# Logits of two graph layers transposed as whole 128-column tiles, and the order of all steps laid anew

## The chip, the cores and the metric

The kernel runs on one core of a Trainium2 chip. The metric is the device time of one execution in microseconds (us); 0.2% of it is 5.8 us. TensorE (PE in the profile, its weight loads PEld), VectorE (DVE), ScalarE (ACT) and GpSimd (POOL) each take their instructions strictly in the order of the program, and wait for one another by semaphores.

## The reference

The input `x` holds 128 graphs of 128 nodes with 256 features; one 128x128 adjacency matrix `adj` (with the diagonal) serves them all. Each of four layers normalises, applies ReLU, runs a graph layer and adds the result to `x`:

```
h = relu(layernorm(x)); x = x + L0(h)   # graph attention, 4 heads of 256, then a second
                                        #   attention with one head over 1024 features, elu,
                                        #   feed-forward 256-256-256, layernorm
h = relu(layernorm(x)); x = x + L1(h)   # attention with 8 heads of 32, masked by adj
h = relu(layernorm(x)); x = x + L2(h)   # deg * (h Wi + b) + adj (h Wj)
h = relu(layernorm(x)); x = x + L3(h)   # graph attention, one head of 128; concat [out, h]
```

An attention head of L0 or L3 has the logits `e[n, m] = leaky(f1[n] + f2[m])`, masked by `adj`, then a softmax over `m` and a product with the projected features. `f1` and `f2` are one number per node and head.

## The kernel before

Every graph goes through six chains, A, B, C, D, F, E (in that order): A and B are the four heads of L0 (logits, softmax, heads' outputs, elu, projection to the second attention), C is L0's second attention and feed-forward, D and F are L1, and E is L2 and L3. The chains work on six graphs at once: in round `i` chain A is at graph `i`, B at `i-1`, up to E at `i-5`. There are 133 rounds, and all but the first and last few hold all six chains. `rounds` (line 244) writes out each engine's steps in a fixed order, the lists `PE_ORDER`, `ACT_ORDER`, `DVE_ORDER` and `POOL_ORDER` (lines 33 to 49). A name is a chain and a step, with `.0` for a first half. A step that waits holds up all later steps of its engine. The steps spoken of:

- `C_fcopy`, `E_fcopy` (POOL): the fp32 pair f1, f2 of each node is split into three bf16 parts, the columns 0 to 5 of `C_f3` and `E_f3`. `A_fcopy` does the same for four heads in `A_f3`, a tile of 128 columns with zeros beside the parts.
- `C_fT`, `E_fT`, `A_fT` (TensorE, line 917): that tile transposed through the identity; it is the weight operand, so the transposition of `C_f3` has 6 weight columns, that of `A_f3` 128. `C_fTc`, `E_fTc` (DVE): the 6 result rows copied from PSUM to `C_fT`, `E_fT`, tiles whose other rows are zero.
- `C_s`, `E_s` (TensorE, lines 973, 974): two bf16 matmuls make the logits f1[n]+f2[m] in PSUM. Then `C_leaky` (ACT), `C_max` (DVE: mask, row maximum), `C_exp` (ACT), `C_pT` (TensorE), `C_attn` (ACT), `C_o` (TensorE, line 986).
- `B_o.0`, `B_o` (TensorE, line 945): heads' outputs, eight 128-column matmul instructions each, from `attnT`, which `A_attn` (ACT) copies after the transpositions `A_pT` of the round before.
- `A_z` (DVE) normalises, `A_zT` (TensorE) transposes, `A_hT` (ACT) copies with ReLU, `A_f` (TensorE, line 875) gives the logits' parts. `A_wh_hi`, `A_wh_lo` project the heads.
- `D_q`, `D_qc`: the queries of L1 and their copy; `F_s` (TensorE, line 1034) its scores, in tiles of 32 rows; `F_pT`, `F_pTc` (ACT, line 476) the transposed probabilities and their copy; `F_rT` (line 870) transposes the reciprocals, after `F_pTc`, since it writes the same bank; `F_o` (line 1053) works in tiles of 32 columns.
- `C_ffn`, `E_ah`, `E_m`, `F_out`, `D_kv` and the four parts of `B_wh` are products of split operands, with 256 or 258 columns.

Of the kernel before, what the change touches and what calls it, by code (L numbers as in the profile page):

```python
# [8 lines left out]
BF16 = mybir.dt.bfloat16  # L9
# [21 lines left out]


PE_ORDER = """
C_fT C_s F_s B_o.0 A_zT C_pT E_ah C_o A_f B_o E_m F_pT.0 A_wh_hi A_wh_lo E_zT3 C_hT A_fT F_pT E_h C_hid D_zT A_s
B_wh.0 F_rT F_o E_fT B_wh.1 E_s C_ffn D_k.0 D_kv B_wh.2 B_wh E_pT F_out E_o D_q A_pT
""".split()
ACT_ORDER = """
C_leaky E_high C_exp C_attn A_hT E_ahhigh A_high F_exp.0 B_neg A_fc C_oexp B_exp B_neg.0 F_pTc.0 F_exp B_exp.0
A_whc_hi E_hT3 C_hTc B_high.0 A_whc_lo E_hc F_pTc C_hidc D_hT C_high D_high A_leaky B_high E_leaky F_high A_exp D_kc
E_exp E_attn B_whc D_qc A_attn  # L40
""".split()
DVE_ORDER = """
E_stats E_moments A_stats C_fTc A_moments D_stats E_z C_max A_z E_low D_moments C_recip F_max.0 E_ahlow F_max
F_sum.0 E_x3 D_z E_stats3 E_moments3 C_min B_h C_h E_z3 B_h.0 F_sum A_fTc B_low.0 F_recip F_rb F_rTc E_fTc F_on
A_max C_y C_stats E_max C_moments F_low C_g A_recip D_vc E_recip A_norm C_x1 F_x2 E_left
""".split()
POOL_ORDER = """
C_fcopy E_rstd A_rstd D_rstd E_xb A_low A_fcopy E_rstd3 C_hb C_xb E_fcopy C_low D_low B_low D_xb C_rstd E_right
""".split()


# [14 lines left out]
def gnn_stack(nc, x, adj, w_heads, a_heads, w_out, a_out, w1, b1, w2, b2, gamma, beta,  # L66
              wqT, bq, wkT, bk, wvT, bv, woT, bo, wijT, b_l2, w_l3, a_l3, out):
    GRAPHS, N, D = x.shape
    P = 128
# [10 lines left out]
    with ExitStack() as ctx:  # L80
        def sb(name, shape, dt=F32):
            return ctx.enter_context(nc.sbuf_tensor(name, shape, dt))
# [4 lines left out]
        def sem(name):  # L87
            return ctx.enter_context(nc.semaphore(name))
# [62 lines left out]
        A_z, A_hT = sb("A_z_t", [P, D]), sb("A_hT_t", [P, D])  # L151
        A_hl = high_low("A_hT", [P, D])
        A_f = sb("A_f_t", [P, 2 * H0])
        A_f3, A_frest = sb("A_f3", [P, P], BF16), sb("A_frest_t", [P, 2 * H0])
# [8 lines left out]
        B_hl = high_low("B_h", [P, HD])  # L163
        wh2 = sb("wh2", [P, D + 2])

        C_f3, C_frest, C_fT = sb("C_f3", [P, 3 * 2], BF16), sb("C_frest_t", [P, 2]), sb("C_fT_t", [P, P], BF16)
        C_l, C_aT = sb("C_l", [P, P]), sb("C_aT", [P, P])
        C_m, C_sum, C_rec = sb("C_m", [P, 1]), sb("C_sum", [P, 1]), sb("C_rec", [P, 1])
        C_e, C_h, C_hb, C_hT, C_hid = (sb(n, [P, D]) for n in ("C_e", "C_h_t", "C_hb_t", "C_hT_t", "C_hid_t"))
        C_hl = high_low("C_hid", [P, D])  # L170
        C_y, C_g = sb("C_y_t", [P, D]), sb("C_g_t", [P, D])
# [3 lines left out]
        D_z, D_hT = sb("D_z_t", [P, D]), sb("D_hT_t", [P, D])  # L175
        D_hl = high_low("D_hT", [P, D])
        D_q, D_k = sb("D_q_t", [P, D]), sb("D_k_t", [P, K, P])
        D_v = sb("D_v_t", [P, D])

        F_s = sb("F_s_t", [P, HEADS_L1, P])  # L180
        F_pT = sb("F_pT_t", [P, HEADS_L1, P])
        F_m, F_sum, F_rec = (sb(n, [P, HEADS_L1]) for n in ("F_m", "F_sum_t", "F_rec"))
        F_rb, F_rT = sb("F_rb_t", [P, D]), sb("F_rT_t", [P, D])
# [3 lines left out]
        E_z, E_hT = sb("E_z_t", [P, D]), sb("E_hT_t", [P, D])  # L187
        E_hl = high_low("E_h", [P, D])
        E_ahl = high_low("E_ah", [P, 2 * D])
        E_h = sb("E_h_t", [P, F3 + 2])  # L190
        E_f3, E_frest, E_fT = sb("E_f3", [P, 3 * 2], BF16), sb("E_frest_t", [P, 2]), sb("E_fT_t", [P, P], BF16)
        E_l, E_aT = sb("E_l", [P, P]), sb("E_aT", [P, P])
        E_m, E_sum, E_rec = sb("E_m_t", [P, 1]), sb("E_sum", [P, 1]), sb("E_rec", [P, 1])

# [17 lines left out]
        consts_built = sem("consts_built")  # L212
# [31 lines left out]
        def rounds(eng, order, steps):  # L244
# [7 lines left out]
            for i in range(GRAPHS + len(CHAINS) - 1):  # L252
# [22 lines left out]
                  (w3_w[:, :, 0:F3], w_l3.rearrange("(k p) d -> p k d", p=P))]  # L275
        loads += [(t[:, :, :], w.rearrange("(k p) d -> p k d", p=P))
                  for t, w in ((w1_w, w1), (w2_w, w2), (wq_w, wqT), (wk_w, wkT), (wv_w, wvT), (wo_w, woT), (wij_w, wijT))]
        ZEROED, BUILT = 11, 22
        DVE_SETUP = 8 + 2 * (K * H0 + KH + K)
        FIRST_LOADED = 16 * (len(first_loads) + len(first_small_loads))  # L280
        LOADED = 16 * (len(loads) + len(small_loads))
# [43 lines left out]
        def _(pool):  # L325
# [4 lines left out]
            pool.memset(minus_half[:, :], -0.5).then_inc(consts_built, 1)  # L330
            pool.memset(eps[:, :], EPS).then_inc(consts_built, 1)
            pool.memset(zeros[:, :], 0.0).then_inc(consts_built, 1)
            pool.memset(A_f3[:, :], 0.0).then_inc(consts_built, 1)
            for t in (A_f1T, C_fT, E_fT):
                pool.memset(t[:, :], 0.0).then_inc(consts_built, 1)
            pool.memset(wa_w[:, :, :], 0.0).then_inc(consts_built, 1)
# [822 lines left out]
```

## Time and profile before

| | |
|---|---|
| median of 3 runs | 2894.32 us (2891.27 to 2897.72) |
| the profiled execution | 2894.04 us, of which its span 2892.3 us |
| busy: TensorE matmuls / weight loads | 2739.9 us (95%) / 2489.8 us (86%) |
| busy: VectorE / ScalarE / GpSimd | 79% / 79% / 61% |
| chain that ended last | PE 93%, DVE 3%, issue 2%, ACT 1% |
| DMA | 44.96 MB, 14 GB/s of HBM traffic over the span |

A row of the timeline gives the start of a block of like instructions, and the time to the end of its last one. Matmuls overlap: the next block starts before the last one's recorded end. So the cost of a block on TensorE is read from its start to the start of the next block, or from its length in the chain of work, where such overlaps are taken off.

### The profile page before, as it was taken

The numbers are of one execution on the slowest core, as the hardware profiler recorded it, in microseconds if no ns is written. First come the engines' busy times: TensorE is split into PE (matmuls) and PEld (weight loads), VectorE is DVE, ScalarE is ACT, GpSimd is POOL, SyncE is SP. The second block draws the span as 40 slices with busy tenths as digits, with TensorE's granted clock in tenths as the row PEclk, the third lists the DMA queues.
The fourth block names the chain that finished last, engine by engine and source line by source line (L and its number), as shares of the span: only waits on it lengthen the run. The fifth ranks groups of instructions, "written<-read, shape, count | busy, mean of one in ns | idle before, by whom it ended". The sixth has DMA issues, their size and how long they took to land.

```text
span 2892.3 us, 74656 instructions
## 1 busy us (share of the span) xinstructions
PE 2739.9 (95%) x23809; PEld 2489.8 (86%) x23809; DVE 2289.1 (79%) x9428; ACT 2282.5 (79%) x7175; POOL 1778.2 (61%) x4510
## 2 busy tenths in 40 slices
PE   2899999999999999999999999999999999999985
PEld 2798888888888888988888988988888888888884
DVE  4688888888888888888888888888888888888874
ACT  2788888888888878878888888888888888888773
POOL 2566666666666666666666666666666666666652
PEclk9999999999999999999999999999999999999996
DMA  3000000000000000000000000000000000000000
GB/s 106 1 12 16 13 14 15 13 14 15 13 15 14 12 16 13 13 16 13 13 16 13 12 16 13 13 16 13 13 16 13 14 14 13 15 14 13 14 7 8
DMA packets 43398, 44.96 MB, mean 16 GB/s; under 512 B 4864, under 2 KB 42496, under 8 KB 42880
## 3 DMA queue, kind: packets, MB, share of 16 engines
q1 hardware_dynamic: 41280, 37.96, 4.2%
q8 instruction: 192, 3.15, 0.5%
q10 hardware_dynamic: 1728, 2.23, 0.3%
q14 instruction: 198, 1.62, 0.2%
HBM read 23.40 MB, written 16.78 MB: 14 GB/s over the span
## 4 chain that ended last, share of the span: by engine, by line
PE 93%; DVE 3%; issue 2%; ACT 1%; SPq 1%; POOL 0%; DMA 0%; DVEq 0%; POOLq 0%
PE pB L960 13%; PE pA L885 12%; PE pB L945 9%; PE pB L996 8%; PE pE L885 6%; PE pF L870 5%; PE pC L996 4%; PE pC L885 3%; PE pF L885 3%; PE pB L885 3%; PE pA L870 3%; PE pC L986 3%; PE pF L1053 3%; PE pA L1034 2%; PE pE L1072 2%; PE pE L875 2%
## 5 line engine op out<-in xcount | busy, mean ns | idle before, releaser
L576 ACT ACTIVATE F_s_t<-F_s_t,F_m 128x128 f32<-128x128 f32 x1024 | 327.6, 404 | 0.0
L960 PE MATMUL pB<-wout_high,B_h_high 128*128 128x258 f32 x1024 | 325.7, 318 | 1.5 <-POOL B_h_low L395 1.5
L960 PE MATMUL pB<-wout_high,B_h_low 128*128 128x258 f32 x1024 | 290.1, 283 | 0.0
L960 PE MATMUL pB<-wout_low,B_h_high 128*128 128x258 f32 x1024 | 289.0, 282 | 0.0
L945 PE MATMUL pB<-attnT,whs 128*128 128x128 f32 x2048 | 285.2, 282 | 0.7 <-ACT attnT L506 0.7
L945 PEld LDWEIGHTS pB<-attnT,whs 128*128 128x128 f32 x2048 | 250.3, 193 | 16.2 <-ACT attnT L506 1.1
L960 PEld LDWEIGHTS pB<-wout_high,B_h_high 128*128 128x128 f32 x1024 | 193.8, 189 | 25.4 <-issue 21.2
L885 PE MATMUL pA<-wh_high,A_hT_high 128*128 128x512 f32 x512 | 211.5, 413 | 0.0
L568 ACT ACTIVATE D_q_t<-pB,bq_c 128x128 f32<-128x128 f32 x256 | 80.1, 364 | 161.9 <-PE pB L996 161.9
L499 ACT ACTIVATE A_l<-A_l,A_m 128x128 f32<-128x128 f32 x512 | 198.2, 396 | 3.8 <-DVE A_m L701 3.8
L885 PE MATMUL pA<-wh_low,A_hT_high 128*128 128x512 f32 x512 | 200.8, 392 | 0.0
L885 PE MATMUL pA<-wh_high,A_hT_low 128*128 128x512 f32 x512 | 200.6, 392 | 0.0
L960 PEld LDWEIGHTS pB<-wout_low,B_h_high 128*128 128x128 f32 x1024 | 194.2, 190 | 3.2
L960 PEld LDWEIGHTS pB<-wout_high,B_h_low 128*128 128x128 f32 x1024 | 192.7, 188 | 0.0
L361 POOL TENSOR_TENSOR E_ve<-E_mv,eps 128x1 f32<-128x1 f32 x256 | 49.0, 191 | 223.4 <-DVE E_mv L667 223.4
L719 DVE SCALAR_TENSOR_TENSOR B_e<-B_e,pB 128x512 f32<-128x512 f32 x256 | 175.1, 684 | 9.9 <-ACT B_e L525 9.8
L786 DVE TENSOR_REDUCE F_sum_t<-F_s_t 128x4 f32<-128x512 f32 x256 | 175.2, 684 | 1.2 <-ACT F_s_t L576 1.1
L802 DVE COPY F_rT_t<-pF 128x256 f32<-128x256 f32 x128 | 54.3, 425 | 147.8 <-PE pF L870 147.8
L687 DVE TENSOR_TENSOR E_ah_low<-pE,E_ah_high 128x512 fp32r<-128x512 f32 x128 | 88.5, 691 | 103.0 <-ACT E_ah_high L476 103.0
L395 POOL TENSOR_TENSOR B_h_low<-B_e,B_h_high 128x512 fp32r<-128x512 f32 x128 | 165.1, 1290 | 4.5 <-ACT B_h_high L531 4.5
L531 ACT ACTIVATE B_h_high<-B_e 128x512 fp32r<-128x512 f32 x256 | 165.5, 647 | 0.3 <-DVE B_e L719 0.3
L476 ACT ACTIVATE F_pT_t<-pF 128x512 f32<-128x512 f32 x256 | 157.8, 616 | 8.1 <-PE pF L870 8.1
(241 smaller groups left out, 11374.2 us busy)
## 6 DMA issues: line engine op xcount, KB each, us to landing
xs<-in_x SPq DMA_DIRECT2D x128, 128.0 KB, 2.0
out_x<-xs SPq DMA_DIRECT2D x128, 128.0 KB, 1.7
a_b<-in_a_heads ACTq DMA_DIRECT2D x1, 1024.0 KB, 5.4
wh_w<-in_w_heads SPq DMA_DIRECT2D x2, 512.0 KB, 8.0
wout_w<-in_w_out SPq DMA_DIRECT2D x1, 1024.0 KB, 6.7
w_w<-in_w SPq DMA_DIRECT2D x2, 256.0 KB, 12.1
wij_w<-in_wijT SPq DMA_DIRECT2D x1, 512.0 KB, 7.2
aout_b<-in_a_out ACTq DMA_DIRECT2D x1, 256.0 KB, 12.0
```

The lines of the kernel that those rows point to most:

```text
L395: pool.tensor_tensor(hl[1][:, cols], x[:, cols], hl[0][:, cols].bitcast(F32), ALU.subtract)\
L476: act.activation(dst, src, ACT.Copy).then_inc(S[signal], 1)
L499: last = act.activation(A_l[:, h, :], A_l[:, h, :], ACT.Exp, scale=-1.0, bias=A_m[:, h:h + 1], accum_out=A_sum[:, h:h + 1])
L531: act.activation(half(B_hl[0], c), half(B_e, c), ACT.Copy).then_inc(S[name_of("B_high", c)], 1)
L576: last = act.activation(F_s[:, h, :], F_s[:, h, :], ACT.Exp, scale=-1.0, bias=F_m[:, h:h + 1])
L719: dve.scalar_tensor_tensor(out=e, in0=e, scalar=-1.0, in1=pB[:, c, :], op0=ALU.add, op1=ALU.max)\
L786: dve.tensor_reduce(total, p, AX.X, ALU.add).then_inc(S["F_sum" if c == K - 1 else "F_sum0"], 1)
L870: last = pe.transpose(dst[:, j * P:(j + 1) * P], src[:, j * P:(j + 1) * P], ident[:, :])
L885: last = pe.matmul(dst, a, b, start=(i == 0), stop=(i == len(terms) - 1))
L945: last = pe.matmul(pB[:, bank, (k % 4) * P:(k % 4 + 1) * P], whs[:, h, c * P:(c + 1) * P], attnT[:, h, :], start=True, stop=True)
L960: last = pe.matmul(pB[:, 0, 0:D + 2], a, w[:, k, :], start=(k == 0 and i == 0), stop=(k == KH - 1 and i == 2))
L996: last = pe.matmul(dst[:, c * P:(c + 1) * P], w[:, k, c * P:(c + 1) * P], hT[:, k * P:(k + 1) * P], start=(k == 0), stop=(k == K - 1))
```

## The change

`C_f3` and `E_f3` become tiles of 128 columns, set to zero once in the setup by two more GpSimd memsets; columns 0 to 5 are filled as before. `C_fT` and `E_fT` now transpose all 128 columns; the same 6 rows of the result are copied. The four lists of steps are written in another order. In TensorE's list `B_o.0` now stands between `C_fT` and `C_s`; `A_f` stands ahead of `C_o`; `A_pT` ahead of `D_q`; `C_hT` ahead of `A_wh_hi`; `C_hid` and `A_fT` ahead of `E_zT3`; `B_wh.0` and `B_wh.1` ahead of `F_pT`, `A_s` and `E_h`; `C_ffn` and `E_fT` between `F_o` and `D_k.0`, `E_s` between `D_k.0` and `D_kv`. On ACT `A_attn` stands ahead of `D_qc`, `A_hT` ahead of `C_attn`. Waits and arithmetic of each step are as they were.

```diff
--- before.py
+++ after.py
@@ -31,21 +31,21 @@
 
 
 PE_ORDER = """
-C_fT C_s F_s B_o.0 A_zT C_pT E_ah C_o A_f B_o E_m F_pT.0 A_wh_hi A_wh_lo E_zT3 C_hT A_fT F_pT E_h C_hid D_zT A_s
-B_wh.0 F_rT F_o E_fT B_wh.1 E_s C_ffn D_k.0 D_kv B_wh.2 B_wh E_pT F_out E_o D_q A_pT
+C_fT B_o.0 C_s F_s A_zT C_pT E_ah A_f C_o B_o E_m F_pT.0 C_hT A_wh_hi A_wh_lo C_hid A_fT E_zT3 B_wh.0 B_wh.1 F_pT
+A_s E_h D_zT F_rT F_o C_ffn E_fT D_k.0 E_s D_kv B_wh.2 B_wh E_pT F_out E_o A_pT D_q
 """.split()
 ACT_ORDER = """
-C_leaky E_high C_exp C_attn A_hT E_ahhigh A_high F_exp.0 B_neg A_fc C_oexp B_exp B_neg.0 F_pTc.0 F_exp B_exp.0
-A_whc_hi E_hT3 C_hTc B_high.0 A_whc_lo E_hc F_pTc C_hidc D_hT C_high D_high A_leaky B_high E_leaky F_high A_exp D_kc
-E_exp E_attn B_whc D_qc A_attn
+C_leaky E_high C_exp A_hT C_attn E_ahhigh F_exp.0 C_oexp A_high B_neg A_fc B_exp B_neg.0 C_hTc B_exp.0 F_pTc.0
+A_whc_hi B_high.0 B_high A_whc_lo F_exp E_hT3 C_hidc C_high F_pTc E_hc A_leaky D_hT D_high A_exp E_leaky F_high D_kc
+E_exp E_attn B_whc A_attn D_qc
 """.split()
 DVE_ORDER = """
-E_stats E_moments A_stats C_fTc A_moments D_stats E_z C_max A_z E_low D_moments C_recip F_max.0 E_ahlow F_max
-F_sum.0 E_x3 D_z E_stats3 E_moments3 C_min B_h C_h E_z3 B_h.0 F_sum A_fTc B_low.0 F_recip F_rb F_rTc E_fTc F_on
-A_max C_y C_stats E_max C_moments F_low C_g A_recip D_vc E_recip A_norm C_x1 F_x2 E_left
+E_stats E_moments A_stats A_moments C_fTc D_stats E_z C_max A_z E_low C_recip F_max.0 D_moments E_ahlow F_max C_min
+C_h E_x3 E_stats3 E_moments3 B_h B_h.0 E_z3 B_low.0 F_sum.0 A_fTc F_sum F_recip D_z F_rb A_max F_rTc E_fTc F_on C_y
+C_stats C_moments E_max F_low C_g A_recip D_vc E_recip A_norm C_x1 F_x2 E_left
 """.split()
 POOL_ORDER = """
-C_fcopy E_rstd A_rstd D_rstd E_xb A_low A_fcopy E_rstd3 C_hb C_xb E_fcopy C_low D_low B_low D_xb C_rstd E_right
+C_fcopy E_rstd A_rstd D_rstd E_xb A_low C_hb A_fcopy E_rstd3 B_low C_xb C_low E_fcopy D_low D_xb E_right C_rstd
 """.split()
 
 
@@ -163,7 +163,7 @@
         B_hl = high_low("B_h", [P, HD])
         wh2 = sb("wh2", [P, D + 2])
 
-        C_f3, C_frest, C_fT = sb("C_f3", [P, 3 * 2], BF16), sb("C_frest_t", [P, 2]), sb("C_fT_t", [P, P], BF16)
+        C_f3, C_frest, C_fT = sb("C_f3", [P, P], BF16), sb("C_frest_t", [P, 2]), sb("C_fT_t", [P, P], BF16)
         C_l, C_aT = sb("C_l", [P, P]), sb("C_aT", [P, P])
         C_m, C_sum, C_rec = sb("C_m", [P, 1]), sb("C_sum", [P, 1]), sb("C_rec", [P, 1])
         C_e, C_h, C_hb, C_hT, C_hid = (sb(n, [P, D]) for n in ("C_e", "C_h_t", "C_hb_t", "C_hT_t", "C_hid_t"))
@@ -188,7 +188,7 @@
         E_hl = high_low("E_h", [P, D])
         E_ahl = high_low("E_ah", [P, 2 * D])
         E_h = sb("E_h_t", [P, F3 + 2])
-        E_f3, E_frest, E_fT = sb("E_f3", [P, 3 * 2], BF16), sb("E_frest_t", [P, 2]), sb("E_fT_t", [P, P], BF16)
+        E_f3, E_frest, E_fT = sb("E_f3", [P, P], BF16), sb("E_frest_t", [P, 2]), sb("E_fT_t", [P, P], BF16)
         E_l, E_aT = sb("E_l", [P, P]), sb("E_aT", [P, P])
         E_m, E_sum, E_rec = sb("E_m_t", [P, 1]), sb("E_sum", [P, 1]), sb("E_rec", [P, 1])
 
@@ -275,7 +275,7 @@
                   (w3_w[:, :, 0:F3], w_l3.rearrange("(k p) d -> p k d", p=P))]
         loads += [(t[:, :, :], w.rearrange("(k p) d -> p k d", p=P))
                   for t, w in ((w1_w, w1), (w2_w, w2), (wq_w, wqT), (wk_w, wkT), (wv_w, wvT), (wo_w, woT), (wij_w, wijT))]
-        ZEROED, BUILT = 11, 22
+        ZEROED, BUILT = 13, 24
         DVE_SETUP = 8 + 2 * (K * H0 + KH + K)
         FIRST_LOADED = 16 * (len(first_loads) + len(first_small_loads))
         LOADED = 16 * (len(loads) + len(small_loads))
@@ -330,7 +330,8 @@
             pool.memset(minus_half[:, :], -0.5).then_inc(consts_built, 1)
             pool.memset(eps[:, :], EPS).then_inc(consts_built, 1)
             pool.memset(zeros[:, :], 0.0).then_inc(consts_built, 1)
-            pool.memset(A_f3[:, :], 0.0).then_inc(consts_built, 1)
+            for t in (A_f3, C_f3, E_f3):
+                pool.memset(t[:, :], 0.0).then_inc(consts_built, 1)
             for t in (A_f1T, C_fT, E_fT):
                 pool.memset(t[:, :], 0.0).then_inc(consts_built, 1)
             pool.memset(wa_w[:, :, :], 0.0).then_inc(consts_built, 1)
```

## Rows read from the trace of the kernel before

**Rows 1.** One round in the steady stretch (span and busy time of each engine, granted clock):
```profile
...
1513.30:1534.90 21.60, 21.18 (x188) 19.34 (x187) 17.66 (x74) 17.73 (x58) 13.82 (x36) 1.00 0.05 13
...
```

**Rows 2.** Waits: engine and tile, line, releaser, total us, times, longest:
```profile
...
PE pC L973 <- DVE C_fT_t L680: 40.4, 128, 0.5
...
PEld pC L917 <- issue: 20.7, 124, 0.2
...
```

**Rows 3.** TensorE timeline of that round (start us, us to the last end, line, tiles, count):
```profile
...
1512.77 0.60 PE L870 MATMUL pA<-ident,A_l 128*128 128x128 f32 x4
1513.30 0.22 PE L917 MATMUL pC<-ident_bf,C_f 128*6 128x128 bf16 x1
1513.82 0.23 PE L973 MATMUL pC<-pick,C_fT_t 128*128 128x128 bf16 x1 [0.31 <-DVE C_fT_t L680]
...
1514.23 0.34 PE L1034 MATMUL pA<-D_k_t,D_q_t 32*128 32x128 f32 x1
...
1514.88 1.16 PE L945 MATMUL pB<-attnT,whs 128*128 128x128 f32 x8
1515.88 0.38 PE L870 MATMUL pA<-ident,A_z_t 128*128 128x128 f32 x2
...
1516.73 0.70 PE L986 MATMUL pC<-wh,C_aT 128*128 128x256 f32 x2
...
```

**Rows 4.** Chain of work of the same round (start us, us, what):
```profile
...
1516.37 0.47 PE pE L1072 x4
1516.84 0.59 PE pC L986 x2
1517.43 0.45 PE pA L875 x4
...
1523.59 0.22 PE pC L870 x2
1523.80 0.08 PE pA L917
1523.88 0.54 PE pF L870 x4
...
1526.91 0.22 PE pF L870 x2
1527.13 0.57 PE pF L1053 x16
1527.74 0.91 PE pB L960 x6
...
```

**Rows 5.** TensorE timeline around F_o and E_fT:
```profile
...
1527.06 0.64 PE L1053 MATMUL pF<-F_pT_t,D_v_t 128*32 128x128 f32 x16
1527.52 0.22 PE L917 MATMUL pE<-ident_bf,E_f 128*6 128x128 bf16 x1
...
```

**Rows 6.** TensorE line 917, its weight loads:
```profile
...
L917 PEld LDWEIGHTS pA<-ident_bf,A_f x128: 95/96/98, 51.8 to 2776.6; 128*128 128x128 bf16 x128
...
L917 PEld LDWEIGHTS pC<-ident_bf,C_f x128: 81/81/81, 75.9 to 2808.2; 128*6 128x6 bf16 x128
...
```

**Rows 7.** ScalarE timeline of the round:
```profile
...
1514.15 0.26 ACT L492 ACTIVATE pC<-pC 128x128 f32<-128x128 f32 x1
...
1515.19 0.19 ACT L542 ACTIVATION_READ_ACCUMULATOR C_l<-C_l,C_m 128x1 f32 x1
...
1516.58 0.38 ACT L470 ACTIVATE A_hT_t<-pA 128x256 f32<-128x256 f32 x1
...
```

**Rows 8.** VectorE timeline of the round:
```profile
...
1514.55 0.29 DVE L701 CUSTOM_DVE_ANT_0 C_l<-pC,mask 128x128 f32<-128x128 f32 x1
1514.77 0.08 DVE L701 DVE_READ_ACCUMULATOR2_ANT C_m<- 128x1 f32 x1
1514.95 0.41 DVE L673 TENSOR_SCALAR A_z_t<-xs,A_mv,A_rs 128x256 f32<-128x256 f32 x1
...
```

**Rows 9.** Groups of instructions: line, tiles, count, busy us, mean ns:
```profile
...
L476 ACT ACTIVATE F_pT_t<-pF 128x512 f32<-128x512 f32 x256 | 157.8, 616 | 8.1 <-PE pF L870 8.1
...
```

## The prediction

> **What bounds the kernel now.** I read the page first, then one round by itself, then TensorE's waits, and then each engine's timeline in that round. The window of one round between two `C_fT` lasts 21.60 us, with the granted clock at 1.00 throughout and TensorE's matmuls busy for 21.18 us; the next two windows are 21.60 us as well [rows 1]. VectorE and ScalarE are busy 17.7 us each, so TensorE's queue sets the round, and what counts is what each block costs between its start and the next one's. About 124 of the 133 rounds are full. One hundredth of a microsecond in a round is therefore 1.2 us in the total, and 0.2% of the time (5.8 us, about what a measurement of this kernel can tell from no change) is 0.047 us in a round.
>
> The list of waits then shows where TensorE stands still. In all 128 graphs it waits before `C_s` for the VectorE copy `C_fTc`, 40.4 us in total, and ahead of `C_fT` its weight loads pause for "issue", 20.7 us in total, with no semaphore to explain it [rows 2]. The timeline gives both in one round [rows 3]: `A_pT` begins at 1512.77 and `C_fT` at 1513.30, 0.53 us for four transpositions that cost 0.44 (0.11 each: `A_f`, four of the same size, takes 0.45 in the chain [rows 4]); `C_fT` to `C_s` is 0.52 us.
>
> A third loss hides in the chain. `C_o` takes 0.59 us there, though its two instructions of 256 columns hold as many columns as `A_f`'s four of 128, at 0.45 [rows 4]. It was released by `C_attn` just too late to load its weights ahead: 0.15 us.
>
> **The change, part by part** (us in a round; minus is a gain).
>
> 1. *`C_fT` is wide.* The pause ahead of it comes where the tile shape changes from 128*128 to 128*6: the next block can start only 0.07 us before the recorded end of the last (1512.77 + 0.60 = 1513.37, `C_fT` at 1513.30 [rows 3]), whereas blocks of one shape overlap more. With 128 columns the shape stays, and 0.53 goes to 0.44: **-0.09**. Against this stands the longer weight load. The rows give 95 ns for 128 columns (`A_fT`) and 81 ns for six [rows 6]; `A_fT` is the same instruction as the new one, and its load lies under the matmul before it. Its price with its surroundings: `C_hT`, `A_fT` and `F_pT` take 0.22 + 0.08 + 0.54 = 0.84 us in the chain, of which six transpositions are 0.67, so 0.17 for `A_fT` [rows 4].
> The Trainium skill, "TensorE: Matmul & The Clock Gate", section "LDWEIGHTS", has the load last as many cycles of 1.2 GHz as it has columns, an estimate of 5 ns for six and 107 for 128. By it the two widened tiles would cost up to 0.2 us a round if nothing hid them; the trace doesn't agree for the narrow one (81 ns). The skill's "TensorEngine Tiling (Array Packing)", section "Key Properties", says that a change of tiling mode drains the engine; by that rule, the trace agrees with the pause.
>
> 2. *`B_o.0` between `C_fT` and `C_s`.* The result of `C_fTc` reaches TensorE 0.52 us after `C_fT` starts [rows 3]; on VectorE `A_moments` now goes ahead of it, which costs some 0.2 more. `B_o.0` (eight instructions, 0.89) covers it. `C_fT` to the next block goes from 0.52 to the 0.17 of part 1: **-0.36**. What `B_o.0` waits for, `attnT`, comes earlier too, since `A_pT` and `A_attn` now precede `D_q` and `D_qc`: from the start of `A_pT` it needs 0.60 + 0.60 + 0.08 for two hand-overs, 1.28, and `D_q`, `C_fT` and `A_pT` give 1.39 until its weights are due. `D_qc` has all of `B_o.0` before `F_s` asks for it.
>
> 3. *`A_zT` loses its cover.* This is what decides. Until now `B_o.0` stood between `F_s` and `A_zT`, and hid the way from `C_s` to `A_z`. In the new order it is behind TensorE's back before `C_s`. VectorE still has `C_max` ahead of `A_z`. From the start of `C_s`: `C_leaky` begins 0.33 later and takes 0.26 [rows 7]; `C_max` can start 0.03 after that, at 0.62 (before it stood at 0.73, behind `E_z`); `A_z` follows 0.22 behind it (the distance of the reading of the accumulator, which is where the next instruction can start), takes 0.41, and TensorE sees it 0.05 later: 1.30 [rows 8]. (Before, `A_z` waited a little for its `A_rstd` instead; in the new order that is ready 0.15 us sooner than `C_max` leaves VectorE.) TensorE needs for `C_s` and `F_s` from 1513.82 to 1514.88, 1.05 us [rows 3]. So it stands **0.25** us at `A_zT`. Bounds: 0.15 if each hand-over is as short as the shortest I see, 0.40 if `C_max` is held by `E_z` as before. The first load after a stand costs 0.06 to 0.11 (`B_o.0`: 1.00 for eight instructions of 0.11 [rows 3]), but after `F_s` it was paid already; the transposition's load is the shorter one: **-0.05**.
>
> 4. *`A_f` ahead of `C_o`.* `C_attn` has time now, so `C_o`'s 0.15 goes: **-0.15**. In its place `A_f` waits for `A_hT`: `A_zT` takes 0.38 (0.44 with the load), `A_hT` 0.38 [rows 3, 7], two hand-overs 0.09, so `A_f`'s weights can load 0.91 after `A_zT` begins. `A_zT`, `C_pT` and `E_ah` fill 0.06 + 0.22 + 0.11 + 0.47 [rows 4], and its load was due 0.11 before their end. With the load uncovered: **+0.15** (0.05 to 0.20). `C_pT` (after `C_exp`, whose accumulator is read 1.56 after `C_s` before and 1.45 now [rows 7]) and `E_ah` (after `E_low`) come due within 0.03 us of their inputs. I cost them at nothing, up to 0.10 otherwise.
>
> 5. *`E_fT` wide and elsewhere.* It sat right behind `F_o`, whose tiles are narrow too (128*32): no change of shape between them, and `E_fT` ran in the time that the change back takes anyhow. From `F_rT` to the end of `B_wh.1` the chain has 0.22 + 0.57 + 0.91 and 0.04 between, 1.74; taking off 0.22 and six times 0.12 leaves 0.80 for `F_o` and `E_fT` [rows 4]. New: `F_o` starts 0.09 late as before, its last instruction ends 0.64 after its start [rows 5], `C_ffn` can start 0.07 before that end, and pays 0.10 for its load: 0.76. Plus `E_fT` apart, 0.17: **+0.13** (0.00 if the wide one is as cheap as its 0.05 of streaming and the drain overlaps, 0.17 at most). `E_fcopy` is done in time by some 0.1.
>
> 6. *`F_rT`.* `F_pTc` now has only `A_s`, `E_h` and `D_zT` over it, 0.21 + 0.45 + 0.22 us. `F_pT` 0.60, the copy 0.62 [rows 9] and two hand-overs of 0.05 make 1.32 until `F_rT`'s load, due at 1.22 and its matmul at 1.33: **+0.05** (0 to 0.15).
>
> 7. *The rest of the orders* I followed on all four engines by the same durations. Nothing else is late: `E_ahlow`, `A_norm`, `E_exp` and `C_fcopy` come 0.1 to 0.3 ahead, `A_low` and `B_low.0` 0.4. The two memsets lie in the setup before VectorE's first input lands: 0.
>
> Sum: -0.09 - 0.36 + 0.25 - 0.05 - 0.15 + 0.15 + 0.13 + 0.05 = -0.07 us, a round of 21.53. Laying the new chain end to end gives 21.56, so I take -0.06. Times 124: -7 us. The profiled execution took 2894.04 us (1.7 us around its span) and the median is 2894.3, so both starting points give **2887 us**. Of the 0.6 us that a round frees, nine tenths are given back in the same round.
>
> **The rivals.**
> - *The new waits don't come.* The 0.6 us gained in parts 1, 2 and 4 stay; part 3, or parts 3 and 4, falls away: a round of 21.3, 124 x 0.31 = 38 us less, about 2856 (2840 to 2875). For it speaks that all four engines have 3.9 us or more to spare but TensorE; against it that part 3 is a chain of dependent steps between two TensorE blocks, in which no spare time helps. Chance 0.20.
> - *The new order is slower.* One mechanism: the path `C_s`, `C_leaky`, `C_max`, `A_z`, `A_zT` takes longer than 1.30, because `E_z` holds VectorE when `C_leaky` ends, as it did before (`C_max` at 0.73), and `C_pT`, `E_ah` and `A_f` behind it are all just on time, so that the delay goes through whole. At 0.11 more in part 3 the round is 21.65: +6 us. With 0.1 more at `E_ah` it is 2912. It decides from a path of 1.41 us on. For it: the near ties. Against: `E_z` should end 0.3 before `C_leaky`. Chance 0.25.
> - *The wide tile doesn't take the pause away*, because the pause is that of a bf16 instruction behind an fp32 one. Against it: there is none ahead of `A_fT`, where the type changes as well. Then part 1 and 0.08 of part 2 are missing, the round is 21.71, 2908. Chance 0.08.
>
> **How the numbers follow.** My forecast (2877 to 2898) has 0.47. Of it 0.25 lie beyond 0.2% faster, 0.22 within; the first rival is all faster; of the second 0.20 is slower, 0.05 within, and the third is slower. So faster 0.45, same 0.27, slower 0.28. The range leaves a tenth on each side: it cuts the first rival at 2855 and the second at 2909.
>
> **What would show it.** Right: no wait of TensorE at `C_s` (from 40.4 us to near 0), no "issue" pause ahead of `C_fT`; a new wait at `A_zT` for `A_z` of some 0.25 us in every graph, 30 us in total; `A_f` waits for `A_hT`; a change of shape now shows ahead of `C_ffn`. Wrong: a wait at `A_zT` under 0.1 us (the first rival), at `C_pT` or `E_ah` of 0.1 and more (the second), or a `C_fT` that costs 0.25 (the third).

## The result

The changed kernel takes 2884.4 us (median of 6 runs, 2882.9 to 2886.2) against 2894.7 us before: the ratio is 0.9965, with a 95% interval of 0.9953 to 0.9976. The forecast was 2887 us. The profiled execution has a span of 2882.8 us, against 2892.3.

The window of one round, as in [rows 1] (span, then busy time of TensorE, weight loads, VectorE, ScalarE, GpSimd, clock, DMA):

```profile
...
1515.24:1536.69 21.45, 20.93 (x188) 19.50 (x187) 17.70 (x75) 18.26 (x56) 13.48 (x35) 1.00 0.04 13
...
```

This round is 0.15 us shorter than the one of [rows 1]. Over the 112 rounds from the 12th to the 124th `C_fT`, the median round went from 21.59 to 21.45 us, 0.13 less, but the mean only from 21.60 to 21.50: 24 of these rounds are now more than 0.05 us above the median, most of them by about 0.2, against 9 before. So these rounds take 11.8 us less (2407.7 against 2419.5), the rest of the span, in which the chains fill and empty, 2.3 us more, and the whole span 9.5 us less. What makes the late rounds late was not looked into. TensorE's waits (total, times, longest), as in [rows 2]: the one at `C_s` is gone from the list, and a new one stands at its head.

```profile
...
PE pA L871 <- DVE A_z_t L674: 93.5, 127, 31.5
...
```

31.5 us of this row are one stand at the start; 62 us in 126 graphs are the new wait. TensorE's timeline in the round (start, length), as in [rows 3]:

```profile
...
1514.34 1.06 PE L997 MATMUL pB<-D_hT_t,wq_w 128*128 128x128 f32 x8
1515.24 0.22 PE L918 MATMUL pC<-ident_bf,C_f 128*128 128x128 bf16 x1
1515.29 1.11 PE L946 MATMUL pB<-attnT,whs 128*128 128x128 f32 x8
1516.24 0.22 PE L974 MATMUL pC<-pick,C_fT_t 128*128 128x128 bf16 x1
...
1516.44 0.37 PE L1035 MATMUL pA<-D_k_t,D_q_t 32*128 32x128 f32 x1
...
1517.63 0.44 PE L871 MATMUL pA<-ident,A_z_t 128*128 128x128 f32 x2 [0.46 <-DVE A_z_t L674]
...
```

`C_fT` costs 0.05 us from its start to that of `B_o.0`, where it took 0.52 to `C_s` before; `F_s` now starts 0.20 after `C_s`, not 0.41; `A_zT` has stood 0.46. The chain of work leads through the new wait (as in [rows 4], with VectorE and ScalarE as in [rows 7, 8]):

```profile
...
1516.53 0.02 issue
1516.55 0.27 ACT pC L493
1516.82 0.03 issue
1516.85 0.02 DVEq L224
1516.87 0.08 issue
1516.95 0.29 DVE C_l L702
...
1517.25 0.34 DVE A_z_t L674
...
1517.63 0.44 PE pA L871 x2
...
```

### The profile page after: what moved, and what is told of

Read it like the earlier page. It is cut to its first block, busy times and chain, and to the rows that moved or that the text cites. A ratio compares the mean times of both kernels' runs of the same rounds, so it can differ in the third digit from the quotient of the medians.

```text
span 2882.8 us, 74531 instructions
## 1 busy us (share of the span) xinstructions
PE 2715.9 (94%) x23682; PEld 2512.7 (87%) x23809; DVE 2300.0 (80%) x9428; ACT 2351.7 (82%) x7175; POOL 1738.6 (60%) x4512
## 4 chain that ended last, share of the span: by engine, by line
PE 89%; DVE 5%; ACT 3%; issue 2%; SPq 1%; POOL 0%; DMA 0%; DVEq 0%; another core or an unknown queue 0%; POOLq 0%
PE pB L961 12%; PE pA L886 12%; PE pB L946 8%; PE pB L997 8%; PE pE L886 7%; PE pF L871 5%; PE pA L871 4%; PE pC L886 4%; PE pC L997 4%; PE pB L886 3%; PE pF L886 3%; PE pE L876 3%; PE pA L876 3%; PE pF L1054 3%; PE pE L1073 2%; PE pC L987 2%
## 5 line engine op out<-in xcount | busy, mean ns | idle before, releaser
L961 PE MATMUL pB<-wout_high,B_h_high 128*128 128x258 f32 x1024 | 299.7, 293 | 3.2 <-DVE B_h_low L688 3.2
L946 PEld LDWEIGHTS pB<-attnT,whs 128*128 128x128 f32 x2048 | 263.0, 194 | 10.4 <-ACT attnT L507 2.2
L702 DVE CUSTOM_DVE_ANT_0 A_l<-pA,mask 128x128 f32<-128x128 f32 x512 | 118.8, 287 | 163.9 <-ACT pA L493 163.2
L362 POOL TENSOR_TENSOR D_ve<-D_mv,eps 128x1 f32<-128x1 f32 x128 | 24.6, 192 | 254.8 <-DVE D_mv L668 254.8
L720 DVE SCALAR_TENSOR_TENSOR B_e<-B_e,pB 128x512 f32<-128x512 f32 x256 | 160.8, 669 | 13.1 <-ACT B_e L526 13.1
L507 ACT ACTIVATE attnT<-pA 128x512 f32<-128x512 f32 x128 | 76.5, 598 | 108.5 <-PE pA L871 108.5
L886 PE MATMUL pE<-wij_high,E_ah_high 128*128 128x256 f32 x512 | 156.8, 306 | 5.1 <-DVE E_ah_low L688 5.1
L526 ACT ACTIVATE B_e<-B_e 128x512 f32<-128x512 f32 x256 | 160.8, 628 | 0.1
L477 ACT ACTIVATE F_pT_t<-pF 128x512 f32<-128x512 f32 x256 | 151.6, 592 | 7.9 <-PE pF L871 7.8
```

What stands on the lines that cost most here:

```text
L526: act.activation(half(B_e, c), half(B_e, c), ACT.Exp, scale=-1.0).then_inc(S[name_of("B_exp", c)], 1)
L720: dve.scalar_tensor_tensor(out=e, in0=e, scalar=-1.0, in1=pB[:, c, :], op0=ALU.add, op1=ALU.max)\
L886: last = pe.matmul(dst, a, b, start=(i == 0), stop=(i == len(terms) - 1))
L946: last = pe.matmul(pB[:, bank, (k % 4) * P:(k % 4 + 1) * P], whs[:, h, c * P:(c + 1) * P], attnT[:, h, :], start=True, stop=True)
L961: last = pe.matmul(pB[:, 0, 0:D + 2], a, w[:, k, :], start=(k == 0 and i == 0), stop=(k == KH - 1 and i == 2))
```

## The experiments

Ratios are to the kernel before, measured beside each variant, with 95% intervals. A difference per round of the loop, times 126 graphs, gives about that of the total. A widened tile has its memset in the setup with it, which the diffs below leave out.

**e1: the new orders, both tiles narrow.**

```diff
-C_f3 ... sb("C_f3", [P, P], BF16)        +C_f3 ... sb("C_f3", [P, 3 * 2], BF16)
-E_f3 ... sb("E_f3", [P, P], BF16)        +E_f3 ... sb("E_f3", [P, 3 * 2], BF16)
```

> The new order of steps with the two tiles of split logits left at 6 columns. My theory (a change of tile shape pauses TensorE): C_fT, between D_q and B_o.0, gets a pause ahead (0.09) and one behind (0.09, plus 0.10 for an uncovered load) where the wide tile costs 0.13 us in all, so +0.15 to +0.2 us a round; E_fT between C_ffn and D_k.0 the same, +0.1 to +0.15. Sum about +0.3 us x 126 = +38 us against the changed kernel, 2922 us, and so slower than the kernel before by 1%. Rival (the width is nearly free, the whole gain is the order): 2884 us within 3. Second rival (the longer weight load counts, 14 ns twice): 2880 us.

Measured: 2934.9 us, 1.0133 (1.0118 to 1.0149), 50 us more than the changed kernel, where I had said 38. The order alone is a loss of 40 us; both rivals fall. TensorE's timeline of e1, around each of the two narrow blocks:

```profile
...
1514.25 0.22 PE L918 MATMUL pE<-ident_bf,E_f 128*6 128x128 bf16 x1
1514.40 1.16 PE L997 MATMUL pB<-D_hT_t,wk_w 128*128 128x128 f32 x8
1515.39 0.22 PE L974 MATMUL pE<-pick,E_fT_t 128*128 128x128 bf16 x1
...
1519.18 1.06 PE L997 MATMUL pB<-D_hT_t,wq_w 128*128 128x128 f32 x8
1520.16 0.22 PE L918 MATMUL pC<-ident_bf,C_f 128*6 128x128 bf16 x1
1520.31 1.16 PE L946 MATMUL pB<-attnT,whs 128*128 128x128 f32 x8
1521.31 0.22 PE L974 MATMUL pC<-pick,C_fT_t 128*128 128x128 bf16 x1
...
```

From `D_q` to `C_s` it takes 2.13 us, in the changed kernel 1.90; from `E_fT` to `E_s` 1.14 against 1.02, and the pause ahead of it comes on top.

**e12: the changed kernel, E_f3 alone narrow.**

```diff
-E_f3 ... sb("E_f3", [P, P], BF16)        +E_f3 ... sb("E_f3", [P, 3 * 2], BF16)
```

> The changed kernel with E_f3 back at 6 columns, C_f3 wide. e1, with both narrow, was 50 us slower than the changed kernel. Its trace shows E_fT's surroundings 0.21 us longer and C_fT's 0.23. So 2884 + 24 = 2908 us (2900 to 2914). Rival (only the width of C_fT counts): 2884 us.

Measured: 2911.6 us, 1.0058 (1.0046 to 1.0071), 27 us more than the changed kernel. So at its new place the width of `E_fT` is worth 27 us, and that of `C_fT`, with `E_fT` narrow, the other 23 (e1 less e12).

**e2 and e3: the kernel before, with C_f3 wide, and with both wide.** The orders are left alone.

```diff
-C_f3 ... sb("C_f3", [P, 3 * 2], BF16)    +C_f3 ... sb("C_f3", [P, P], BF16)      (e2 and e3)
-E_f3 ... sb("E_f3", [P, 3 * 2], BF16)    +E_f3 ... sb("E_f3", [P, P], BF16)      (e3)
```

> The kernel before with only C_f3 widened, orders as before. My theory: the issue pause ahead of C_fT goes (0.09 us a round), the wait of C_s for C_fTc stays at 0.31 us: -0.09 x 126 = -11 us, 2883 us. Rival (the pause belongs to a bf16 instruction behind fp32, not to the shape): 2894 us, pause still there.

> The kernel before with both tiles widened, orders as before. My theory: C_fT gains 0.09; E_fT, right behind F_o with its narrow tiles, gains nothing and loses the cover of the change back, +0.05 us (0.00 to 0.13): about -0.04 x 126 = -5 us, 2889 us, so 3 to 10 us slower than with C_f3 alone. Rival (each wide tile saves a pause): E_fT gains 0.09 too, 2872 us.

Measured: e2 2896.0 us, 1.0004 (0.9995 to 1.0013); e3 2893.1 us, 0.9993 (0.9984 to 1.0002). Against the kernel before neither can be told from no change, and my 11 us for `C_fT` were wrong. So was my forecast for `E_fT`, 3 to 10 us slower: e3 is 2.9 us faster than e2, and 9 of its 11 times lie below every one of e2's; its rounds take 21.58 us in the mean against 21.60. So at the old place the wide `E_fT` is a small gain. The pause itself did go, as the theory said and its rival denied (`A_pT` to `C_fT` 0.44 us now), but `F_s` came no earlier. TensorE's timeline of e2:

```profile
...
1512.87 0.60 PE L871 MATMUL pA<-ident,A_l 128*128 128x128 f32 x4
1513.31 0.22 PE L918 MATMUL pC<-ident_bf,C_f 128*128 128x128 bf16 x1
1513.83 0.23 PE L974 MATMUL pC<-pick,C_fT_t 128*128 128x128 bf16 x1 [0.31 <-DVE C_fT_t L681]
...
1514.33 0.34 PE L1035 MATMUL pA<-D_k_t,D_q_t 32*128 32x128 f32 x1 [0.21 <-ACT attnT L507]
...
```

The bracket is the wait: `F_s` stands 0.21 us for `attnT`, since its scores go to a bank that `A_attn` must have read first. The chain of e2 leads from `D_q` through both ScalarE copies to `F_s`, past `C_fT` and `C_s` altogether:

```profile
...
1512.70 0.35 PE pB L997 x3
...
1513.34 0.36 ACT D_q_t L569
1513.70 0.50 ACT attnT L507
1514.19 0.14 issue
1514.33 0.34 PE pA L1035
...
```

So the 0.41 us from `C_s` to `F_s` in [rows 3] was a third wait, which the kernel before shows only as "issue" at the weight loads of `F_s`. What is saved ahead of it was to be lost at it.

**e7: e2 with A_pT ahead of D_q, and A_attn ahead of D_qc.**

```diff
-... E_pT F_out E_o D_q A_pT      (PE)       +... E_pT F_out E_o A_pT D_q
-E_exp E_attn B_whc D_qc A_attn   (ACT)      +E_exp E_attn B_whc A_attn D_qc
```

> The kernel before with C_f3 wide (e2, 2896 us) and one more edit: A_pT ahead of D_q on TensorE, A_attn ahead of D_qc on ScalarE. New theory (F_s waited for A_attn, which absorbed what the wide tile saved): F_s starts 0.88 us after C_fT, when D_qc is done, instead of 1.02; the pause ahead of C_fT stays away: -0.14 x 126 = -17 us, 2879 us, so as fast as the whole change or faster, with no other part of the new order. Rival (F_s is held by its change of tile shape, not by attnT): 2896 us.

Measured: 2878.8 us, 0.9943 (0.9930 to 0.9955), as the new theory said. `F_s` starts at 1504.62, 0.88 after `C_fT`, and its last releaser is `D_qc`. The timeline of TensorE's weight loads:

```profile
...
1504.26 0.10 PEld L974 LDWEIGHTS pC<-pick,C_fT_t 128*128 128x128 bf16 x1 [0.53 <-DVE C_fT_t L681]
...
1504.62 0.18 PEld L1035 LDWEIGHTS pA<-D_k_t,D_q_t 32*128 32x128 f32 x1 [0.24 <-ACT D_q_t L569]
...
```

One wide tile and two swaps are 5.6 us faster than the whole change. The chain of this round leads from `D_q` through `D_qc` to `F_s` and not through `C_fT`:

```profile
...
1503.94 0.64 ACT D_q_t L569 x2
...
1504.62 0.37 PE pA L1035
...
```

So the wide tile may have no part in the 16 us that e7 is faster than the kernel before. The two swaps with `C_f3` narrow, which would tell, were not run.

**e6: the changed kernel with B_o.0 back behind F_s**, and `C_fTc` back ahead of `A_moments`.

```diff
-C_fT B_o.0 C_s F_s A_zT      (PE)       +C_fT C_s F_s B_o.0 A_zT
-A_stats A_moments C_fTc      (DVE)      +A_stats C_fTc A_moments
```

> The changed kernel with B_o.0 put back between F_s and A_zT, and C_fTc back ahead of A_moments; all else as changed. It undoes the move on which parts 2 and 3 of my sum rest. New theory (e2 showed that F_s, too, waited in the kernel before, for A_attn, shown as issue; what brings the gain is A_pT and A_attn ahead of D_q and D_qc): C_fT to C_s 0.52, C_s to F_s until D_qc is there, 0.88 after C_fT, then F_s 0.66 and B_o.0 1.00, A_zT at 2.54 after C_fT against 2.39 now, the wait at A_zT gone and A_f's lateness as it was: +0.15 us x 126, 2903 us. Rival (my recorded one: the move of B_o.0 alone freed 0.36 and cost 0.20): +0.16 us, the same time, but with F_s 0.41 behind C_s, at 0.93, which would show in the trace. Second rival (the cover matters most): +0.4 us, 2935 us.

Measured: 2887.4 us, 0.9974 (0.9964 to 0.9985): only 3 us above the changed kernel, where the theories said 19, 19 and 51. The new places are as the new theory has them (`C_s` 0.53 after `C_fT`, `F_s` 0.88, `A_zT` 2.53, where the changed kernel has it at 2.39). But it took these 0.14 us as lost for the whole round, and more than half is got back, since `A_zT`, which does not stand here, has its weights loaded ahead: `A_zT` to `B_o` is 1.84 us against 1.90. How much is left over many rounds is seen from the starts of the 12th and the 124th `C_fT`, in TensorE's timelines. In the changed kernel:

```profile
...
311.28 0.22 PE L918 MATMUL pC<-ident_bf,C_f 128*128 128x128 bf16 x1
...
2718.98 0.22 PE L918 MATMUL pC<-ident_bf,C_f 128*128 128x128 bf16 x1
...
```

In e6:

```profile
...
307.24 0.22 PE L918 MATMUL pC<-ident_bf,C_f 128*128 128x128 bf16 x1
...
2721.29 0.22 PE L918 MATMUL pC<-ident_bf,C_f 128*128 128x128 bf16 x1
...
```

These 112 rounds take 2407.7 us in the changed kernel (21.50 each) and 2414.1 in e6 (21.55): 6.4 us more. The rest of the span, filling and emptying the chains, takes 3.2 us less in e6 (471.9 against 475.1), where `A_zT` does not stand for 1.12 us twice before the chains are full, as it does in the changed kernel. That makes the 3 us, and they are all that the place of `B_o.0`, which my forecast put at the centre, is worth.

**e11: the changed kernel with C_o ahead of A_f again**, and `C_attn` ahead of `A_hT`.

```diff
-... E_ah A_f C_o B_o      (PE)       +... E_ah C_o A_f B_o
-C_exp A_hT C_attn         (ACT)      +C_exp C_attn A_hT
```

> The changed kernel with C_o ahead of A_f on TensorE and C_attn ahead of A_hT on ScalarE, as before. Part 4 of my sum said that C_o's lateness (0.15) goes and A_f's (0.15) comes: the same time, 2884 us within 4. Rival (the swap is a gain of the change): 2900 us, 0.12 us a round more. Third: C_o waits less than A_f did: 2875 us.

Measured: 2882.3 us, 0.9964 (0.9951 to 0.9976), the same as the changed kernel. One lateness takes the other's place, as part 4 of the sum had it.

**e4 and e5: what A_zT waits for is done a round ahead.** `A_stats+`, `A_moments+` and `A_rstd+` work on the next graph (`g + 1`), so `A_z` has its input at once.

```diff
-                    g = i - CHAINS.index(name[0])
+                    g = i + name.endswith("+") - CHAINS.index(name[0])
...
-            for i in range(GRAPHS + len(CHAINS) - 1):
+            for i in range(-1, GRAPHS + len(CHAINS) - 1):
...
 DVE:  e4  E_stats E_moments C_fTc D_stats A_z E_z ... F_rb A_stats+ A_moments+ A_max ...
       e5  E_stats E_moments A_z C_fTc D_stats E_z ... F_rb A_stats+ A_moments+ A_max ...
 POOL: e4  ... B_low C_xb A_rstd+ C_low ...
       e5  ... E_right C_rstd A_rstd+
```

> The changed kernel, but A_stats, A_moments and A_rstd are done one round ahead (a steps' list entry with a plus sign means the next graph), and A_z stands ahead of E_z and C_max on VectorE. TensorE's order is untouched. It takes away what A_zT waits for. My theory (several steps are late together): the wait of 0.46 us at A_zT goes and most of it comes back at C_pT, since C_exp is read 1.55 us after C_s and C_pT is now due at 1.08; A_f is no longer late, its load is covered: -0.15 us (0.05 to 0.25) a round, -19 us, about 2866 us. Rival (the wait at A_zT is the whole loss): -0.46 x 126 = -58 us, 2826 us. Second rival (E_z or A_low come later and cost as much): 2884 us.

Measured: 2992.9 us, 1.0337 (1.0323 to 1.0352). The miss is one of my placement: GpSimd reached `A_rstd+` before VectorE had `A_moments+`, and held up `C_low` behind it. The first of these rows of TensorE's waits is that one; the second is the one I had foretold:

```profile
...
PE pC L886 <- POOL C_hid_low L396: 108.2, 125, 1.5
PE pC L983 <- ACT C_l L543: 40.6, 128, 1.0
...
```

`C_pT` started 1.60 us after `C_s`; I had put the end of `C_exp`, which it waits for, at 1.55.

> As e4, with the steps done a round ahead set where their engines are idle: A_rstd last in GpSimd's round (in e4 it stood ahead of C_low and held it up, C_ffn waited 1 us for it), A_z right behind E_moments. TensorE's order is that of the changed kernel. My theory (several steps are late together): C_pT starts 1.60 us after C_s, as in e4, A_f 2.25 after it instead of 2.41 counting its uncovered load: -0.15 us a round x 126 = -19 us, 2866 us. Rival (the wait at A_zT, 0.46 us, was the whole loss): 2826 us. If a third path is as long: 2884 us.

Measured: 2857.8 us, 0.9868 (0.9853 to 0.9883), 27 us less than the changed kernel, where I had said 19. The wait of 0.46 us at `A_zT` went, and one of 0.30 us at `C_pT` came (TensorE's timeline):

```profile
...
1503.87 0.22 PE L974 MATMUL pC<-pick,C_fT_t 128*128 128x128 bf16 x1
...
1504.73 0.44 PE L871 MATMUL pA<-ident,A_z_t 128*128 128x128 f32 x2
1505.46 0.33 PE L983 MATMUL pC<-ident,C_l 128*128 128x128 f32 x1 [0.30 <-ACT C_l L543]
...
1506.12 0.61 PE L876 MATMUL pA<-wa_w,A_hT_t 128*128 128x128 f32 x4
...
```

**e8: e5 with B_o.0 over the path to C_pT.** On e5:

```diff
-C_fT B_o.0 C_s F_s A_zT C_pT (PE)    +C_fT A_zT C_s F_s B_o.0 C_pT
```

> As e5, and TensorE's order C_fT A_zT C_s F_s B_o.0 C_pT E_ah A_f: since A_z is ready a round ahead, A_zT can cover a part of the wait for C_fTc, and B_o.0 covers the path from C_s to C_pT. By my durations C_s 0.52 after C_fT, F_s 0.88 (D_qc), B_o.0 1.54, C_pT 2.53, A_f 3.12 against 3.41 in the changed kernel: -0.29 us a round x 126 = -37 us, 2848 us. Rival (the round is held elsewhere once these waits go): as e5. Second rival (a wait of 0.3 us or more at C_s or F_s remains): 2884 us.

Measured: 2842.6 us, 0.9818 (0.9804 to 0.9831), the fastest kernel of this study: 42 us below the changed kernel and 52 below the one before. TensorE's timeline:

```profile
...
1510.64 0.22 PE L918 MATMUL pC<-ident_bf,C_f 128*128 128x128 bf16 x1
1511.02 0.44 PE L871 MATMUL pA<-ident,A_z_t 128*128 128x128 f32 x2 [0.16 <-DVE A_z_t L674]
1511.30 0.22 PE L974 MATMUL pC<-pick,C_fT_t 128*128 128x128 bf16 x1
...
1511.52 0.37 PE L1035 MATMUL pA<-D_k_t,D_q_t 32*128 32x128 f32 x1
...
1512.18 1.16 PE L946 MATMUL pB<-attnT,whs 128*128 128x128 f32 x8
1513.17 0.27 PE L983 MATMUL pC<-ident,C_l 128*128 128x128 f32 x1
...
1513.76 0.60 PE L876 MATMUL pA<-wa_w,A_hT_t 128*128 128x128 f32 x4
...
```

`F_s` starts 0.88 after `C_fT` and `A_f` 3.12, both as computed. `A_zT` stands 0.16 us for `A_z`, but that costs next to nothing in this round: at 123 of the 128 graphs the weight loads of `F_s` wait for `D_qc` in any case, and the two paths end within 0.05 us of each other.

**e9 and e10: further on.** The edit is on e8's; e9 has it on the changed kernel's lists, e10 on those of the kernel before, with `C_f3` wide, the steps of e5 a round ahead, the two swaps of e7, `C_attn` behind `A_hT`, `C_o` behind `A_f`, and `E_f3` narrow.

```diff
-C_fT A_zT C_s F_s B_o.0 C_pT             (PE)     +C_fT A_zT C_s B_o.0 F_s C_pT
-E_stats E_moments A_z C_fTc D_stats      (DVE)    +A_z E_stats E_moments C_fTc D_stats
```

> As e8 (2842.6 us), with A_z ahead of E_stats on VectorE and B_o.0 between C_s and F_s. In e8 F_s stood until D_qc was done, 0.88 us after C_fT. My theory: C_s starts 0.52 after C_fT, B_o.0 0.66, F_s 1.6, C_pT 2.37 against 2.53: -0.16 us a round x 126 = -20 us, 2822 us. Rival (C_exp, at least 1.60 after C_s, or F_max.0, which is 0.7 later now and frees the bank for B_o, holds TensorE): 2840 us or more.

> The same edits as e9 on the lists of the kernel before, with C_f3 wide and E_f3 left narrow, so that E_fT stays in the shadow of F_o's change of shape. If part 5 of my sum holds (the new place and width of E_fT cost 0.1 us a round): 2812 us, 10 us less than e9. Rival (the middle of the old order is tight: E_zT3 had its A_z like inputs only 0.1 us ahead, and comes late when the round shrinks): 2830 us or more.

Measured: e9 2856.2 us, 0.9869 (0.9856 to 0.9883), 14 us slower than e8 and 34 above its forecast; e10 2889.1 us, 0.9982 (0.9973 to 0.9991), 77 above its own. Both miss. In e9 `C_s`, `B_o.0` and `F_s` start as I said, but `C_pT` comes 2.04 us after `C_s`. ScalarE's timeline (the wait in brackets) shows why:

```profile
...
1521.51 0.26 ACT L492 ACTIVATE pC<-pC 128x128 f32<-128x128 f32 x1
1522.38 0.42 ACT L470 ACTIVATE E_h_high<-E_z_t 128x256 fp32r<-128x256 f32 x1 [0.61 <-DVE E_z_t L673]
1522.70 0.38 ACT L542 ACTIVATE C_l<-C_l,C_m 128x128 f32<-128x128 f32 x1
...
```

`A_z` delays `E_stats`, with it `E_rstd` and `E_z`; `E_high` waits for `E_z`, and `C_exp` is queued behind `E_high` on ScalarE. I had followed the path of chain C and not what stands ahead of it in its engine's queue. In e10 this is not what holds: there `C_pT` starts 2.36 us after `C_fT`, on time. But `C_fT` waits for `C_fcopy` at 122 graphs, 42.0 us in total, 0.33 us a round, where it waits 1.9 us in total in e9. The chain of work of e10 shows what stands ahead of `C_fcopy` on GpSimd:

```profile
...
1530.45 0.65 POOL A_ve L361
...
1531.17 0.68 POOL A_rs L363
1531.85 0.17 POOL C_f L373
...
```

The first two rows are `A_rstd+`, the third begins `C_fcopy`. I had put `A_rstd+` last in GpSimd's round, so ahead of the next `C_fcopy`. It is the mistake of e4 once more, a step done ahead that holds up an urgent one in its queue. Why its first instruction takes 0.68 us here (median) and 0.19 in the kernel before is open.

## Why the prediction was right, and where its steps were not

The total was right (2887 for 2884.4), and so was the form: a gain freed and mostly given back in the same round, with a new wait at `A_zT`. That the total is so close is in part luck. The usual round gained twice what I had said (0.13 us for 0.06), which by my factor of 124 would be 17 us; late rounds and a longer filling and emptying, which my sum put at nothing, took 7 of them away. Compared by stretches of the round, from the timelines of before and after:

| stretch | predicted | measured |
|---|---|---|
| `A_pT`'s surplus, and `C_fT` to `A_zT` (parts 1 to 3) | -0.25 | -0.28 |
| `A_zT` to `B_o` (part 4) | 0.00 | +0.07 |
| `B_o` to the next `C_fT` (parts 5, 6) | +0.18 | +0.08 |
| round | -0.07 | -0.13 |

- *Part 1* was right on the pause: with 128 columns it is gone, in e2 and after. But in the old order it was worth nothing (e2), and in the new one more than I gave (23 us by e1 and e12), since there other blocks follow at once. The change of shape is on both sides of the narrow `C_fT` in the old order too, but the wait for `C_fTc` lay over what is lost behind it, and the wait of `F_s` over what is lost ahead. The wide tile costs 0.05 to 0.07 us, not 0.17. I had read that price at one place, `A_fT` ahead of `F_pT`; in the changed kernel `A_fT` stands ahead of `E_zT3`, another fp32 transposition, which starts 0.05 us after it. Why more was lost at the old place is open.
- *Part 2* forecast a gain for the wrong reason. I took the 0.36 us as freed by `B_o.0` covering `C_fTc`. e2 shows that in the kernel before `F_s` waited for `A_attn` right behind, so that the stand at `C_s` was not the last one to end; e7 shows that moving `A_pT` and `A_attn` forward frees it, with `B_o.0` where it was; e6 shows that `B_o.0` can go back for 3 us.
- *Part 3* named the mechanism, and both its terms were off: `C_s` and `F_s` take 0.86 us without the wait in them, not 1.05, and the path to `A_z` 1.39, not 1.30, because `C_max` starts 0.14 after `C_leaky` ends where I took 0.03 (the chain above has it as 0.03, 0.02 and 0.08, rounded). So the wait was 0.46 by the trace, and 62 us in total where I wrote 30. The first error changes only where the wait begins, not when `A_zT` starts. The second made the way from `C_s` to `A_zT` 0.08 us longer than forecast (0.33 more than before, not 0.25), and `C_fT` to the next block, 0.05 us where I had 0.17, about made up for it: luck again.
- *Part 4* was right (e11). Of the 0.07 nearly all is `A_zT` itself, whose load is not covered: 0.28 us to `C_pT` against 0.22.
- *Part 5* had `E_fT` narrow as free at the old place; by e3 against e2 the wide one is 3 us better even there. At the new place I had the cost too high, again by the 0.17. Narrow there would have cost 27 us (e12). *Part 6* was right: `D_zT` to `F_rT` takes 0.28 us, where two transpositions take 0.22.
- *The rivals.* The first (no new waits) falls by the trace; e5 and e8, which take the wait away or fill it, come to 27 and 42 us, of the size of its 38. The second (a path of 1.41 us or more) came near, at 1.39, but not by its mechanism: `E_z` was done when `C_leaky` ended, and VectorE had been idle for 0.32 us when `C_max` started. The third (the pause stays) falls by e2.

What isn't settled is which of the other moves in the new order costs something. e7 has none of them but the two swaps, and is 5.6 us faster than the change; its 112 rounds take 2404.1 us, 3.6 less, and filling and emptying 1.8 less. The moves weren't tried one by one.

## What to carry to other kernels

A wait in a list of an in-order engine says how long it stands there, not what it would gain to take it away: the next wait may end at the same time, and then shows as "issue" or not at all. Shorten one and look at the chain of the result before shortening the next. When a block is moved to cover one path, write down which path it covered until then; and follow a step's path through every queue, with what stands ahead of it there. Of the 42 us that e8 gained on the changed kernel, 27 came from taking work off the path (a round ahead, e5), and 15 from an order that became possible by it.

## What the hardware showed

- A transposition with 6 weight columns between blocks of 128x128 costs 0.10 us more than one with 128 (e1: 0.15 us to the next block against 0.05), and some 0.1 more at the block ahead of it (e1: 0.98 us for `D_q` against 0.90), although its weights load faster (81 ns [rows 6] against 95 to 100). The Trainium skill, "TensorEngine Tiling (Array Packing)", section "Key Properties", says that a change of tiling mode drains TensorE. The two prices would fit that; whether a load of 6 columns is such a change no run here shows.
- The hand-over from ScalarE to VectorE took 0.14 us behind `C_leaky`, which writes PSUM, and 0.03 us behind `E_ahhigh`, which writes SBUF. Whether the memory makes the difference, the second semaphore that `C_max` waits for, or its kind of instruction, was not tried.
